# Projection one tile further ahead, selection and placement in alternate steps, and normal rows on ScalarE in the combine stage

**Trace summary.** One profiled execution on the slowest core, in us unless ns is written; L12 is line 12 of the kernel. 1 busy time (PEld: TensorE's weight loads), 2 busy tenths in 40 slices (PEclk: granted clock), 3 DMA queues, 4 the chain that ended last, 5 costly groups with the idle time before them and its releaser, 6 DMA issues. The chain is left out here.

```text
span 2108.8 us, 42654 instructions
## 1 busy us (share of the span) xinstructions
PE 1930.0 (92%) x14231; PEld 843.9 (40%) x14231; DVE 1607.7 (76%) x2929; ACT 1481.7 (70%) x3088; POOL 1297.2 (62%) x1639
## 2 busy tenths in 40 slices
PE   5878999999999999999999999999999455599998
PEld 3431333333333333333333333333333344488887
DVE  3469899999999999999999999999960343574444
ACT  2211899989999899999899998999988211353433
POOL 3347777777777777777777777777760333443331
PEclk9975999999999999999999999999999656599999
DMA  4466576766677766777666677667752443531110
GB/s 113 148 183 179 152 198 190 202 190 181 191 188 211 190 182 192 197 194 200 189 181 191 187 204 198 181 193 193 202 168 75 132 126 106 166 119 43 37 39 16
DMA packets 315813, 338.69 MB, mean 161 GB/s; under 512 B 34303, under 2 KB 288720, under 8 KB 315473
## 3 DMA queue, kind: packets, MB, share of 16 engines
q1 hardware_dynamic: 304352, 312.78, 53.8%
q0 software_dynamic: 4688, 12.71, 2.0%
q10 hardware_dynamic: 6560, 10.49, 1.6%
HBM read 191.19 MB, written 137.22 MB: 156 GB/s over the span
## 5 line engine op out<-in xcount | busy, mean ns | idle before, releaser
L771 DVE TENSOR_REDUCE a_top<-a_m 128x1 f32<-128x512 f32 x2048 | 1273.2, 682 | 106.7 <-PE a_m L632 95.7
L756 ACT ACTIVATE a_p<-a_sc 128x512 f32<-128x512 f32 x2048 | 1109.1, 604 | 136.5 <-PE a_sc L653 55.6
L632 PE MATMUL a_m<-a_mk,a_mq 48*128 48x512 f16 x2048 | 724.8, 394 | 19.5 <-DVE a_top L771 18.0
L671 PE MATMUL a_o<-a_p,a_v 128*32 128x512 f32 x4096 | 546.3, 605 | 0.7 <-ACT a_p L756 0.7
L653 PE MATMUL a_sc<-a_ql,a_kk 51*128 51x512 f16 (+3 forms) x1280 | 414.2, 350 | 0.9 <-ACT a_p L756 0.5
L560 POOL TENSOR_SCALAR a_over<-a_diff 128x512 f32<-128x512 f32 (+2 forms) x384 | 365.8, 953 | 33.6
L653 PE MATMUL a_sc<-a_qr,a_kk 51*128 51x512 f16 (+3 forms) x1152 | 337.2, 346 | 0.2
L742 ACT ACTIVATE a_stage<-a_r 128x384 f32<-128x384 f32 x512 | 250.9, 490 | 72.8 <-PE a_r L625 66.3
L661 PE MATMUL a_sc<-a_ident,a_band 128*128 128x128 f32 x1472 | 274.1, 293 | 0.0
L632 PEld LDWEIGHTS a_m<-a_mk,a_mq 48*128 48x128 f16 x2048 | 191.3, 94 | 145.5 <-DVE a_top L771 88.8
L653 PEld LDWEIGHTS a_sc<-a_ql,a_kk 51*128 51x128 f16 x1280 | 116.6, 93 | 297.2 <-ACT a_p L756 233.7
(11 more groups left out here) (175 smaller groups left out, 2089.2 us busy)
## 6 DMA issues: line engine op xcount, KB each, us to landing
band_rows<-a_stage SPq DMA_DIRECT2D x128, 764.0 KB, 4.6
a_band<-band_rows SPq DMA_DIRECT2D x128, 512.0 KB, 4.5
a_band<-band_rows SPq DMA_DIRECT2D x128, 256.0 KB, 5.4
a_mq<-q_stack SPq DMA_DIRECT2D x64, 192.0 KB, 5.3
a_kk<-k_stack SPq DMA_DIRECT2D x64, 192.0 KB, 3.8
raw<-in_L_ffn_w ACTq DMA_DIRECT2D x10, 1024.0 KB, 5.5
a_v<-v_all SPq DMA_DIRECT2D x32, 256.0 KB, 4.5
a_mk<-k_stack SPq DMA_DIRECT2D x64, 96.0 KB, 5.4
```

Of the source, the lines that this page charges most:

```text
L632: pe.matmul(ring[(4 * T + x) % 3][:], mq[at, k, t * P:(t + 1) * P], mk[at, k, c0:c0 + 4 * P], start=True, stop=True).then_inc(to_take, 1)
L671: mm = pe.matmul(o[VC * g:VC * g + VC, :], v[:, k, j], pb[:, s % 2, 4 * P * g:4 * P * (g + 1)], start=j == 0, stop=True, skip_group_check= ...
L756: act.activation(pb[:, s % 2, 4 * P * bank:4 * P * (bank + 1)], sc[u % 3][:], ACT.Exp, scale=SOFT).then_inc(exps, 1)
L771: dve.tensor_reduce(top[:, k, t, quarter_:quarter_ + 1], ring[(4 * T + x) % 3][:], AX.X, ALU.max).then_inc(taken, 1)
```

**Old kernel.**

| what | us |
|---|---|
| measured, median of 3 | 2110.93 |
| the profiled execution's own time | 2111.42 |
| its span in the trace | 2108.8 |
| combine stage: first normal rows begin to be turned on TensorE | 1659.4 |
| combine stage: the last matmul that turns them begins | 1807.7 |
| last slots made on VectorE (end) | 1814.9 |
| eight fills issued on the SyncE queue | 1816.0 to 1825.1 |
| last scatter issued on GpSimd (end) | 1821.8 |
| first work of the experts stage | 1827.1 |
| from 1655 to 1809: TensorE busy | 89.6 |
| from 1655 to 1809: VectorE busy | 75.1 |
| from 1655 to 1809: ScalarE busy | 28.6 |

**Reference program.**

```python
x = x + attention(_layernorm(x))               # ends in ctx @ Wo + bo
n = _layernorm(x)
logits = n @ wr + br
top_p, top_i = top_k(softmax(logits), 2)
gate, top1 = top_p[:, 0] / (top_p[:, 0] + top_p[:, 1]), top_i[:, 0]
for e in range(8):
    hout = gelu(n @ w1[e] + b1[e]) @ w2[e] + b2[e]
    out = out + where(top1 == e, hout * gate, 0)
x = x + out
```

**Change tried.** TensorE issues the projection of tile i+1 in step i, ahead of scoring tile i-2 and turning tile i-1. VectorE no longer makes the normal rows: it makes one small `shift` (minus mean times reciprocal deviation) and ScalarE forms the rows as x times scale plus shift. Scoring on VectorE moves one step earlier, choosing goes to the odd steps, placing and the low half of the weights to the even ones. The ring of rows has four buffers instead of three, ScalarE's loads and high halves of the weights move to the odd steps, and the eight fills at the end are shared by the queues of SyncE and ScalarE. The core of the diff:

```diff
-XR, GR = 4, 3
+XR, GR = 4, 4
...
-                for e in range(NE):
+                for e in range(0, NE, 2):
                     t = sp.value_load(tail[0:1, e:e + 1], min_val=e * ROOM, max_val=e * ROOM + N)
                     sp.dma_start(hbm["xs"][ds(t, P)], fill[:]).then_inc(filled, 16)
-                sp.wait_ge(filled, 16 * (NE + 1))
+                sp.wait_ge(filled, 16 * (NE // 2 + 1))
...
-                for i in range(ST + 1):
+                for i in range(ST + 2):
                     if i < ST:
                         act.wait_ge(mv_done, B * i + B)
                         sem_wait(act, rs_done, i - 1)
                         act.activation(sd[:, i % 2], mine(i)[:, :, RSTD], ACT.Sqrt, bias=eps[:]).then_inc(sd_done, 1)
-                    if i >= 1:
+                    if i >= 3 and i % 2 == 1:
+
+                        m = (i - 3) // 2 + 2
+                        load(m // 2, m % 2)
+                    if 1 <= i <= ST:
+                        k, to = (i - 1) % 2, mine(i - 1)
+                        act.wait_ge(shift_done, i)
+                        sem_wait(act, turned, i - 2)
+                        for b in range(B):
+                            act.activation(xn[:, k, b], to[:, b, 0:E], ACT.Identity, bias=shift[:, k, b:b + 1],
+                                           scale=to[:, b, RSTD:RSTD + 1]).then_inc(xn_done, 1)
                         act.wait_ge(turned, i)
                         sem_wait(act, lp_done, i - 2)
                         act.activation(xnt[:, (i - 1) % 2], pn[(i - 1) % 2][:], ACT.Copy).then_inc(xnt_done, 1)
-                    if i < ST and i % 2 == 0:
+                    if i < ST and i % 2 == 1:
                         e, k = i // 4, i // 2 % 2
                         act.wait_ge(raw_in[k], 16 * e + 16)
                         act.activation((w1, w2)[k][0][:, e], raw[k][:], ACT.Copy, scale=WS).then_inc(hi_done, 1)
-                    if i >= 2 and i % 2 == 0:
-                        load(i // 4 + (i // 2 % 2), (i // 2 + 1) % 2)
+
+                act.wait_ge(tail_done, 1)
+                for e in range(1, NE, 2):
+                    t = act.value_load(tail[0:1, e:e + 1], min_val=e * ROOM, max_val=e * ROOM + N)
+                    act.dma_start(hbm["xs"][ds(t, P)], fill[:]).then_inc(filled_too, 16)
+                act.wait_ge(filled_too, 16 * (NE // 2))
...
+                def project_out(i):
+                    k = i % 2
+                    pe.wait_ge(ct_in[k], 32 * (i // 2) + 32)
+                    sem_wait(pe, x1_done, i - 1)
+                    for b in range(B):
+                        for m in range(2):
+                            mm = pe.matmul(po[k][:, b], ct[:, k, b, m], wo[:, m], start=m == 0, stop=m == 1, skip_group_check=True)
+                    mm.then_inc(o_done, 1)
...
+                project_out(0)
                 for i in range(ST + 2):
-                    if i < ST:
...
-                    if i >= 5 and i % 2 == 1:
-                        rank((i - 5) // 2)
+                    if i + 1 < ST:
+                        project_out(i + 1)
+                    if i >= 4 and i % 2 == 0:
+                        rank((i - 4) // 2)
+                    if i >= 2:
+                        score(i - 2)
                     if 1 <= i <= ST:
...
+                        turn(i - 1)
...
-                    sem_wait(dve, turned, i - 1)
-                    for b in range(B):
-                        dve.tensor_scalar(xn[:, k, b], to[:, b, 0:E], to[:, b, MEAN:MEAN + 1], to[:, b, RSTD:RSTD + 1],
-                                          ALU.subtract, ALU.mult).then_inc(xn_done, 1)
+                    sem_wait(dve, xn_done, B * (i - 1))
+                    dve.scalar_tensor_tensor(out=shift[:, k], in0=to[:, :, MEAN], scalar=-1.0, in1=to[:, :, RSTD],
+                                             op0=ALU.mult, op1=ALU.mult).then_inc(shift_done, 1)
...
-                    if i >= 3:
-                        scored(i - 3)
+                    if i >= 2:
+                        scored(i - 2)
+                    if i >= 3 and i % 2 == 1:
+                        if i == 3:
+                            dve.wait_ge(consts, 5)
+                        choose((i - 3) // 2)
+                    if i >= 2 and i % 2 == 0:
+                        low(i - 2)
                     if i >= 4 and i % 2 == 0:
-                        if i == 4:
-                            dve.wait_ge(consts, 5)
-                        choose(i // 2 - 2)
-                    if i >= 5 and i % 2 == 1:
-                        place((i - 5) // 2)
-                    if i < ST and i % 2 == 1:
-                        low(i)
-                scored(ST - 1)
-                choose(GROUPS - 1)
+                        place((i - 4) // 2)
                 place(GROUPS - 1)
```

More of the change, by code:

```diff
@@ L869, in combine @@
         eps, warm, sd = sb("c_eps", [P, 1]), sb("c_warm", [P, 1]), sb("c_sd", [P, 2, B])
+        shift = sb("c_shift", [P, 2, B])
         equal, masked, oh = (sb(f"c_{n}", [P, 4, NE]) for n in ("equal", "masked", "oh"))
@@ L891, in combine @@
             sem(f"c_{n}") for n in ("eps", "xb", "o", "x1", "stats", "mv", "sd", "rs", "xn", "turned", "xnt", "lp", "l"))
-        step, oh_done, ranked, gap_done, named, slot_done, tail_done, filled, tables = (
-            sem(f"c_{n}") for n in ("step", "oh", "ranked", "gap", "named", "slot", "tail", "filled", "tables"))
+        shift_done = sem("c_shift_done")
+        step, oh_done, ranked, gap_done, named, slot_done, tail_done, filled, filled_too, tables = (
+            sem(f"c_{n}") for n in ("step", "oh", "ranked", "gap", "named", "slot", "tail", "filled", "filled_too", "tables"))
         x_h = io["L0_attn_q"].rearrange("b (t p) e -> p t b e", p=P)
@@ L1029, in rank @@
                     mm.then_inc(ranked, 1)
-                for i in range(ST + 2):
-                    if i < ST:
-                        k = i % 2
-                        pe.wait_ge(ct_in[k], 32 * (i // 2) + 32)
-                        sem_wait(pe, x1_done, i - 1)
-                        for b in range(B):
-                            for m in range(2):
-                                mm = pe.matmul(po[k][:, b], ct[:, k, b, m], wo[:, m], start=m == 0, stop=m == 1, skip_group_check=True)
-                        mm.then_inc(o_done, 1)
-                    if i >= 5 and i % 2 == 1:
-                        rank((i - 5) // 2)
-                    if 1 <= i <= ST:
[L1043 to L1057, removed]
@@ new lines, in project_out, with score @@
+                def project_out(i):
[6 more added lines that the diff above has]
+                    mm.then_inc(o_done, 1)
+                def score(i):
+                    k = i % 2
+                    pe.wait_ge(xnt_done, i + 1)
+                    sem_wait(pe, l_done, i - 1)
+                    for b in range(B):
+                        for m in range(2):
+                            mm = pe.matmul(pl[k][:, b], xnt[:, k, b, m], wr[:, m], start=m == 0, stop=m == 1, skip_group_check=True)
+                    mm.then_inc(lp_done, 1)
@@ new lines, in turn @@
+                def turn(i):
+                    k = i % 2
+                    pe.wait_ge(xn_done, B * i + B)
+                    sem_wait(pe, xnt_done, i - 1)
+                    for b in range(B):
+                        for m in range(2):
+                            mm = pe.transpose(pn[k][:, b, m], xn[:, k, b, m * P:(m + 1) * P], ident[:])
+                    mm.then_inc(turned, 1)
+                project_out(0)
+                for i in range(ST + 2):
+                    if i + 1 < ST:
[4 more added lines that the diff above has]
+                        score(i - 2)
+                    if 1 <= i <= ST:
+                        turn(i - 1)
```

**Estimate beforehand.** In the combine stage a loop of waits through the engines, no single engine, sets the pace. 15 tiles times 3.1 us (46), plus 4 at the end, minus 2 for the first turning, saves 48: 2063 us, range 2046 to 2076.

**Outcome.** The kernel now needs 2.5% less time.

| what | before | after |
|---|---|---|
| measured, median | 2111.86 us (4 runs) | 2058.16 us (4 runs, 2052.97 to 2060.08) |
| span of the profiled execution | 2108.8 us | 2054.7 us |

The ratio is 0.9747, with a 95% interval from 0.9724 to 0.9769: 53.7 us faster, where 48 were forecast.

The account below looks back on a forecast made before the run.

Parts of the forecast that it names:

- the waits named: Combine loop: TensorE stands 63.5 us, 4 a tile, for normal rows; VectorE 36.8 us for the scatter of an old pair.
- The fourth buffer ends the wait for the scatter: VectorE in the combine loop: a fourth ring buffer gives the scatter two more tiles, so its 36.8 us wait is gone.
- The early projection as the thing that shortens the loop: TensorE in the combine loop: projecting a tile ahead fills the time of add, statistics and normal rows; 3.1 us saved a tile.
- A pace of 6.8 us a tile: Combine loop: average time of a tile after the change, against about 9.9 us before; 15 tiles save 46 us.
- The two ends of the estimate: Time of a combine tile: TensorE's 7.0 us at the 0.50 clock, near 5.7 by VectorE's list at the high clock.
- a busier TensorE: Combine stage: TensorE, if idle less, may be granted more of the high clock; it had 0.50 and 0.83 there.
- Two us for the later first turning: Start of the combine loop: the first turning now stands behind the third tile's projection, a loss of 2 us.
- Four us at the end from a second queue for the fills: End of the combine stage: two queues issue the fills and the last scatter becomes the limit, saving 4 us.
- Rows on ScalarE as free, and the alternating steps as neutral: Combine loop: VectorE loses 0.8 us a tile, ScalarE gains about 0.9 and stays near 3; the sum charges no cost.
- The way to no gain: Combine loop: context loads pressed with 1 MB weight loads, or ScalarE's longer list, keep its length: about 2110 us; within 0.2% 0.03.

**Why the prediction was right, and which of its terms were not.**

**Outcome.** The forecast was 2063 us (2046 to 2076) with 0.95 for faster; measured were 2058.2, 53.7 us less than before. The direction and the waits named were right. The terms were not all of the size given, and the credit went in part to the wrong pieces of the change. That the total came within 6 us is in part luck. The loop over the tiles gained 58.1 us where 46 were forecast, and the two ends of the stage lost 3.7 us where they were to gain 2. Inside the loop a gain that the sum did not name (the place of scoring) and a cost that it put at nothing (rows on ScalarE and moved steps) offset each other in part.

**The main cause** is TensorE's order of issue together with the ring of row buffers. A kernel with only these two, and VectorE's, ScalarE's and SyncE's lists as before, took 2044.8 us: 67 us less than before and 13 less than the full change. Step by step, from 2112: a fourth ring buffer alone gave 2088.9 (-23); scoring of tile i-2 put ahead of turning tile i-1 gave 2061.8 (-27); the projection issued a tile ahead gave 2044.8 (-17). The rest of the change then costs 13 us again.

**The fourth buffer ends the wait for the scatter: right, but worth less than the wait.** VectorE had stood 36.8 us for it in five tiles, and the buffer alone saved 23. The two tiles of a pair with the wait took 13.4 and 8.9 us from turning to turning, so a wait of 7.4 us cost about 4.5. The rest was hidden behind another wait: with four buffers VectorE waited for the projection in 15 tiles (50.1 us), where before it did so in 10 (43.7 us). With the full change but three buffers the wait came back with 27.7 us and the kernel was 15 us slower.

**The early projection as the thing that shortens the loop: only part of it.** Putting each projection back into its own step made the full change 19 us slower. The larger step was one that the sum did not name, the place of scoring. Before, TensorE's list was: turn tile i-1 (which waits for its normal rows), then score tile i-2, then project. Scoring needs nothing from the turning that stood ahead of it, so work that was ready stood behind work that was not. With scoring ahead of turning, the mean of a tile went from 8.31 to 6.58 us, and the kernel became 27 us faster than with the fourth buffer alone. Part of this is the clock, which was granted at 0.75 in the mean instead of 0.65: the 14 projections in the loop took 44.3 us instead of 50.8, so my estimate from these sums is that 6.5 of the 25.9 us by which the loop got shorter go with the clock. No run separates the two. The Trainium skill states in "PSUM — Partial Sum Buffer" (Engine vs sequencer instructions) that matmuls start and complete in program order. The trace agrees: with the fourth buffer alone, all of the 1.71 us of scoring in the tile looked at came after a turning that had waited 2.32 us.

**A pace of 6.8 us a tile: mis-sized, 6.0 measured** (90.2 us for 15 tiles). The two ends of the estimate were 7.0 us at the low clock and 5.7 at the high one. In the stretch at the low clock three tiles took 6.58 us each (turnings at 1683.96 and 1703.70 us), in the stretch at the high one 5.26 (1668.18 and 1683.96). So both were some 0.4 us too long. That the new pace is TensorE's held in the low stretch, where it was busy for 18.87 of 19.70 us. In the high one VectorE was the fuller engine, as the forecast had it (13.84 of 15.80 us), and TensorE still waited for normal rows; over the loop TensorE is busy 75% and waits 21.1 us for them. The granted clock did rise, from 0.61 to 0.69 in the mean of the loop, but the reason given, a busier TensorE, is not what the rows show: the low stretch was granted 0.50, and the high one 0.96 with TensorE busy for only 9.99 of 15.80 us.

**Two us for the later first turning: mis-sized, 5.3 measured.** Turning of the first tile now stands behind the projection of the third, which waited 3.4 us for its context tile to land and then took 3.78 us. The first two projections also took 6.22 us instead of 5.21.

**Four us at the end from a second queue for the fills: not there.** From the last slots to the next stage it is 12.2 us before and 11.6 after. I had let the scatter end about 2 us after its last issue; the next stage begins 5.3 us after it, before and after alike. So, as far as these rows tell, the scatter was as late as the fills all along, and halving the fills' 9.0 us of issue gains 0.6.

**Rows on ScalarE as free, and the alternating steps as neutral: wrong.** The fourth buffer and TensorE's new order took 2044.8 us with the lists of the other engines as before, and 2058.2 with all of the change. The same two kernels with each projection in its own step took 2061.8 and 2077.0. Both pairs say that the rest of the change costs 13 to 15 us. About 5 of it go with the rows: made on VectorE again they gave 2053.6 us, and the loop took 83.4 us instead of 90.2, though by the time of the kernel this step is at the edge of what the runs can tell. One half of a tile's rows takes 590 ns on ScalarE; on VectorE it took 414 before and 500 when it was put back. On ScalarE it stands behind 1.90 us of weights in each second tile. The Trainium skill says in "Perfetto Trace Analysis" (Optimizing Scalar/DVE Operations) that work may be handed from VectorE to ScalarE where VectorE is saturated. Here it was busy 47% of the loop before, so the condition was not met; with the new order and the rows on VectorE it was busy for 72.2 of 83.4 us, 87%, and the runs show no gain of the move there either. Whether it would pay in the 2044.8 us kernel, where VectorE is busy 94% of the loop, was not tried.

The other 9 us lie in the moved steps and what moved with them (the rank sums, ScalarE's loads, the second queue), and their cause is open. The trace has a candidate: VectorE takes the logits of tile i-2 in the step in which TensorE makes them, and with all of the change it waits 25.2 us for them. But with the rows back on VectorE that wait is 6.6 us, and 0.7 in the 2044.8 us kernel, which takes the logits one step later; these 5.9 us do not make up the 9 by themselves. The granted clock in the loop differs between the two as well, 0.68 and 0.82. Neither was tried by itself.

**The way to no gain** was that loads of context tiles, or ScalarE's longer list, keep the loop as long as it was. In the loop after the first turning TensorE waited for no context tile; ScalarE's rows did cost, but about 5 us and not the gain.

**What to carry to other kernels.**

On an engine that runs its list in order, look at what stands behind each instruction that waits: work whose input is already there belongs ahead of it. Here that was one block moved by a few lines, and with 27 us it was the largest of the three steps. Try such a reordering on the engine that waits before moving work between engines: here the moves gave 13 us back, and VectorE's list, pulled one step closer to TensorE's, began to wait for it (25.2 us for logits). The total of a wait need not be what its removal brings (23 of 36.8 us here), as another wait may lie behind it. And where two paths end nearly together, as fills and scatter do, shortening one brings little (0.6 us).

**What the runs showed of the hardware that was not expected.**

TensorE's granted clock did not follow its busy share. In the kernel after it was busy 7.18 of 10 us at 0.97 (1665 to 1675) and 10.00 of 10 us at 0.50 (1685 to 1695). Over the whole loop, kernels with almost the same busy share were granted 0.69 (68.05 of 90.20 us) and 0.82 (57.83 of 75.10 us). The busy share is itself in part a result of the clock: in these two stretches a projection took 1.89 us in the first and 3.62 us in the second.
